# The last batch's values stored inside the attention that follows, and the norm's pieces moved within the first attention

**Profile.** The page is one execution under the profiler, slowest core; times in us unless marked ns, Lnnn a source line. Parts: engine busy times, 40 slices in busy tenths (PEclk is TensorE's granted clock), DMA queues, the critical chain, the costliest instruction groups (busy, mean ns, idle before and its releaser), DMA issues. The chain is left out here.

```text
span 2916.0 us, 53545 instructions
## 1 busy us (share of the span) xinstructions
PE 2709.1 (93%) x20504; PEld 1972.1 (68%) x20504; DVE 1813.4 (62%) x3076; ACT 1310.8 (45%) x2505; POOL 1586.8 (54%) x1452
## 2 busy tenths in 40 slices
PE   7999699999998899969999999999986998899999
PEld 6888577777776688845665666656644765678777
DVE  5443478777774766347767767767737886453453
ACT  1212265556664444226666666666652433222222
POOL 0000388888886655218888888888874775000000
PEclk9999799999999999979999999999997999899999
DMA  6554355444444677322232232232214331412211
GB/s 243 211 214 160 105 146 134 128 136 124 135 133 124 234 255 255 150 88 75 80 84 75 79 85 75 78 85 75 78 44 132 105 105 44 151 46 99 94 37 36
DMA packets 209694, 345.18 MB, mean 118 GB/s; under 512 B 33137, under 2 KB 117745, under 8 KB 209442
## 3 DMA queue, kind: packets, MB, share of 16 engines
q1 hardware_dynamic: 209442, 341.78, 37.6%
HBM read 213.72 MB, written 126.88 MB: 117 GB/s over the span
## 5 line engine op out<-in xcount | busy, mean ns | idle before, releaser
L941 DVE TENSOR_REDUCE cross_shift<-cross_mx 128x1 f32<-128x1024 f32 x512 | 590.2, 1210 | 128.4 <-PE cross_mx L647 128.4
L818 ACT ACTIVATE cross_weights<-cross_et 128x512 f32<-128x512 f32 x1024 | 536.9, 600 | 213.0 <-PE cross_et L703 206.2
L883 POOL TENSOR_TENSOR cross_chain<-cross_chain,cross_weights 128x1024 f32<-128x1024 f32 x192 | 456.0, 2410 | 0.0
L937 DVE CUSTOM_DVE_ANT_0 self_mx<-self_mx,self_tri 128x128 f32<-128x128 f32 (+7 forms) x512 | 373.0, 781 | 63.0 <-PE self_mx L647 56.2
L818 ACT ACTIVATE self_weights<-self_et 128x512 f32<-128x512 f32 x576 | 300.7, 604 | 205.2 <-PE self_et L703 205.1
L647 PE MATMUL cross_mx<-cross_k_stack,cross_q_stack 97*128 97x512 f32 x1024 | 366.0, 440 | 20.8 <-DMA cross_k_stack<-len_mask 19.3
L883 POOL TENSOR_TENSOR cross_chain<-cross_weights 128x1024 f32<-128x1024 f32 x128 | 312.4, 2441 | 132.5 <-ACT cross_weights L818 132.4
L873 POOL TENSOR_TENSOR self_pair<-self_weights 128x896 f32<-128x896 f32 (+3 forms) x256 | 335.4, 1332 | 0.0
L703 PE MATMUL cross_et<-cross_q_stack,cross_k_stack 99*128 99x512 f32 x1024 | 331.5, 404 | 0.8 <-ACT cross_weights L818 0.6
L647 PE MATMUL self_mx<-self_k_stack,self_q_stack 97*128 97x512 f32 (+3 forms) x768 | 223.7, 374 | 40.5 <-DMA self_k_stack<-len_mask 28.2
L647 PEld LDWEIGHTS cross_mx<-cross_k_stack,cross_q_stack 97*128 97x128 f32 x1024 | 166.4, 192 | 130.4 <-DVE cross_shift L941 68.8
(11 more groups left out here) (272 smaller groups left out, 4834.8 us busy)
## 6 DMA issues: line engine op xcount, KB each, us to landing
self_k_stack<-k_split SPq DMA_DIRECT2D x192, 128.0 KB
self_q_stack<-q_split SPq DMA_DIRECT2D x192, 128.0 KB
cross_k_stack<-k_split SPq DMA_DIRECT2D x192, 128.0 KB
cross_q_stack<-q_split SPq DMA_DIRECT2D x192, 128.0 KB
proj_raw<-in_xt SPq DMA_DIRECT2D x16, 1024.0 KB, 8.3
v_heads<-proj_v_batch SPq DMA_DIRECT2D x8, 2048.0 KB, 7.9
q_split<-proj_stage0hi SPq DMA_DIRECT2D x16, 512.0 KB, 2.8
q_split<-proj_stage0lo SPq DMA_DIRECT2D x16, 512.0 KB, 4.4
```

The lines of the kernel that those rows point to most:

```text
L818: act.activation(pt[n % 2][buffer][:, at:at + width], bank_of(n, k)[:, 0:width], ACT.Exp, scale=SCALE)\
L883: pool.tensor_tensor(chain[n % 2][c][:, :], so_far[:, :], pt[n % 2][i][:, :], ALU.add).then_inc(sum_done, 1)
L937: dve.tensor_tensor_reduce(out=scores(n, j, 0, end), in0=scores(n, j, 0, end), in1=tri_sb[:, S - end:S], scale=-1.0, scalar=3e38, op0=ALU.add,
L941: dve.tensor_reduce(out, scores(n, j, 0, S), AX.X, ALU.max, negate=True).then_inc(mx_read, 1)
```

**Starting point.**

| what | value |
|---|---|
| median of 3 runs | 2917.2 us (2915.72 to 2918.79) |
| the profiled execution | 2917.94 us, span 2916.0 us |
| TensorE busy | 2709.1 us, 93% of the span |
| VectorE / ScalarE / GpSimd busy | 62% / 45% / 54% |
| mean granted TensorE clock | 0.965 |
| 306 to 323 us: TensorE busy | 0.08 of 17.00 us |
| 1260 to 1279 us: TensorE busy | 0.32 of 19.00 us |

**Reference program.**

```python
z  = _mha(x, x, Wq1, Wk1, Wv1, mask0, causal=True)
x1 = _layernorm(x + z, ln1_g, ln1_b)
mask1 = 1.0 - jnp.all(x1 == 0, axis=2, keepdims=True).astype(x1.dtype)
z  = _mha(x1, context, Wq2, Wk2, Wv2, mask1, causal=False)
x2 = _layernorm(x1 + z, ln2_g, ln2_b)
...
# in _mha, for each batch and head
lengths = jnp.sum(energy[:, :, 0, :] != 0, axis=-1)
energy  = jnp.where(cols[None, None, None, :] >= lengths[:, :, None, None], -jnp.inf, energy)
score   = jax.nn.softmax(energy / jnp.sqrt(dk), axis=-1)
out     = jnp.einsum('bhst,bhtk->bhsk', score, V) * m
```

**Modification.** The buffer `v_batch` and its semaphore are moved out of the projections, to the whole program. The last batch's values are no longer stored at a projection's end; the attention that follows stores them in four pieces of four heads, in its heads 2 to 5, and waits for them before it loads head 48. In `proj1` the length mask is stored before the values. In `self`, the norm's DMAs of a head are issued ahead of the two rows of maxima of the next head; the load of a tile's `z` goes one head later than that of its `x`; the transpose of the finished tile goes from five heads after the tile's start to seven, that of the denominators from head 18 to 19; both stand ahead of the second half of the values and of the row's transpose. In `proj2`, `turn_den` follows the first feature block.

```diff
 project, batch():
-                sp.wait_ge(v_done, NC * (b + 1))
-                sp.dma_start(v_heads...[b, :, :, :], vb[:, :, :]).then_inc(v_out, 16)
                 sp.wait_ge(mrow_done, b + 1)
                 sp.dma_start(len_mask...[b, :, :], f32(mrow[:, :])).then_inc(mrow_out, 16)
+                if not last:
+                    sp.wait_ge(v_done, NC * (b + 1))
+                    sp.dma_start(v_heads...[b, :, :, :], vb[:, :, :]).then_inc(v_out, 16)
...
-            sp.wait_ge(v_out, 16 * B)
             sp.wait_ge(mrow_out, 16 * B)

 attend, bank_order():
-                    if k == FIRST and n + 1 < HEADS:
-                        yield "row", n + 1
-                    if k == FIRST and norm and n == 18:
+                    if k == FIRST and norm and n == 19:
                         yield "den", 0
                     if k == FIRST and beside(n, 0) is not None:
                         yield "z", beside(n, 0)
-                    if k == FIRST and beside(n, 5) is not None:
-                        yield "x1", beside(n, 5)
+                    if k == FIRST and beside(n, 7) is not None:
+                        yield "x1", beside(n, 7)
+                    if k == FIRST and n + 1 < HEADS:
+                        yield "row", n + 1
 attend, sync:
             def load(n):
                 u = n % RING
+                if n == (B - 1) * H:
+                    sp.wait_ge(stored.stored, 16 * (B - 1 + PIECES))
...
+            def store_values(i):
+                heads = slice(i * H // PIECES, (i + 1) * H // PIECES)
+                rows = v_heads.rearrange("(b h) p f -> b p h f", h=H)[B - 1, :, heads, :]
+                sp.dma_start(rows, stored.rows[:, heads, :]).then_inc(stored.stored, 16)
...
 norm_rows(n):
-                if n == 17:
+                if n == 18:
                     ...  (load of the denominators)
+                if beside(n, -1) is not None:
+                    load_z(beside(n, -1))
                 if beside(n, -2) is not None:
-                    load_tile(beside(n, -2))
+                    load_x(beside(n, -2))
...
                 if n >= 2:
                     store(n - 2)
+                if 2 <= n < 2 + PIECES:
+                    store_values(n - 2)
+                if norm:
+                    norm_rows(n)
                 if n + 1 < HEADS:
                     max_rows(n + 1)
-                if norm:
-                    norm_rows(n)
 attend, tensor, causal_head(n):
                 exp_block(n, 4)
+                turn_norm(n)
                 if n:
                     values(n - 1, 1)
                 if n + 1 < HEADS:
                     turn_max(n + 1)
-                turn_norm(n)
 attend, vector:
+                if norm:
+                    norm_early(n)
                 if n + 1 < HEADS:
                     max_rows(n + 1)
-                if norm:
-                    norm_early(n)
 norm_project:
-            store_values(B - 1)
...
-            sp.wait_ge(v_out, 16 * B)
...
                         if b == 0 and j == 0 and h == 0:
+                            turn_den()
                             turn_keep(0, 1)
...
             pe.wait_ge(ready, 2)
-            turn_den()
             turn_keep(0, 0)
```

More of the change, by code:

```diff
@@ L100, in _, with project @@
                     sp.sem_clear(sem)
-def project(nc, stage, q_src, kv_src, key_mask, wq, wk, wv, sel, iota, scr):
+def project(nc, stage, q_src, kv_src, key_mask, wq, wk, wv, sel, iota, scr, values):
     q_split, k_split, v_heads, len_mask = scr
@@ L114, in project @@
         st = [[s.sb(f"stage{i}{t}", [P, S], F32R) for t in ("hi", "lo")] for i in range(2)]
-        vb = s.sb("v_batch", [P, H, NC * DK])
+        vb, v_out = values.rows, values.stored
         keep = s.sb("keep", [P, S]) if key_mask is not None else None
@@ L146, in project @@
         staged_out = [s.sem(f"staged_out{i}") for i in range(2)]
-        v_out = s.sem("v_out")
         mrow_out = s.sem("mrow_out")
@@ L187, in batch @@
                     load_source(b + 1, 1)
-                sp.wait_ge(v_done, NC * (b + 1))
-                sp.dma_start(v_heads.rearrange("(b h) p f -> b p h f", h=H)[b, :, :, :], vb[:, :, :]).then_inc(v_out, 16)
                 sp.wait_ge(mrow_done, b + 1)
                 sp.dma_start(len_mask.rearrange("(b h) t -> b h t", h=H)[b, :, :], f32(mrow[:, :])).then_inc(mrow_out, 16)
+                if not last:
+                    sp.wait_ge(v_done, NC * (b + 1))
+                    sp.dma_start(v_heads.rearrange("(b h) p f -> b p h f", h=H)[b, :, :, :], vb[:, :, :]).then_inc(v_out, 16)
             load_w(0)
@@ L380, in _, with attend @@
                 batch(b, b == B - 1)
-def attend(nc, stage, causal, ident, tri, scr, z_t, den, norm=None):
+def attend(nc, stage, causal, ident, tri, scr, z_t, den, stored, norm=None):
     q_split, k_split, v_heads, len_mask = scr
@@ L420, in attend @@
     FIRST = half_end[HALVES // 2 - 1]
+    PIECES = 4
     BASE = {20 + 5 * c: c for c in range(NC)} if norm else {}
@@ L437, in attend @@
         s = Space(nc, ctx, stage)
+        s.sems.append(stored.stored)
         qst = [s.sb(f"q_stack{i}", [P, S], F32R) for i in range(RING)]
@@ L584, in store, with load_z, load_x @@
                 sp.dma_start(den[n, :].rearrange("(r x) -> r x", r=HPG), acc_sb[n % 2][0:P:DK, 2 * P:]).then_inc(z_out[n % 2], 16)
-            def load_tile(c):
+            def load_z(c):
+                wait(sp, y_done, c)
+                sp.dma_start(z[:, :, :], z_t[0, :, row_block(c, True)].rearrange("(g p) s -> p g s", p=P)).then_inc(z_in, 16)
+            def load_x(c):
                 if c >= 2:
@@ L591, in load_tile @@
                 sp.dma_start(x[c % 2][:, :], norm.x_rows[0, c * P:(c + 1) * P, :]).then_inc(x_in[c % 2], 16)
-                wait(sp, y_done, c)
-                sp.dma_start(z[:, :, :], z_t[0, :, row_block(c, True)].rearrange("(g p) s -> p g s", p=P)).then_inc(z_in, 16)
             def norm_rows(n):
@@ L667, in turn_norm @@
             def turn_norm(n):
-                if norm and n == 18:
+                if norm and n == 19:
                     pe.wait_ge(den_in, 16)
@@ L681, in turn_norm @@
                     last.then_inc(z_turned, 1)
-                c = beside(n, 5)
+                c = beside(n, 7)
                 if c is not None:
@@ L951, in norm_early @@
             def norm_early(n):
-                if n == 18:
+                if n == 19:
                     dve.wait_ge(den_turned, 1)
@@ L1030, in _ @@
                     norm_late(n)
+@dataclass
+class Values:
+    rows: object
+    stored: object
 @dataclass
@@ L1073, in tile_after, with norm_project @@
     return None if isinstance(b, int) and b == B - 1 else (b + 1, c + ahead - NC)
-def norm_project(nc, stage, ident, first, z_t, den, kv_src, wk, wv, sel, iota, scr):
+def norm_project(nc, stage, ident, first, z_t, den, kv_src, wk, wv, sel, iota, scr, values):
     q_split, k_split, v_heads, len_mask = scr
@@ L1129, in norm_project @@
         counted, length_done, mrow_done = s.sem("counted"), s.sem("length_done"), s.sem("mrow_done")
-        v_done, v_out, mrow_out = s.sem("v_done"), s.sem("v_out"), s.sem("mrow_out")
+        v_done, mrow_out = s.sem("v_done"), s.sem("mrow_out")
         staged_out = [s.sem(f"staged_out{i}") for i in range(2)]
@@ L2336, in _ @@
                 sp.wait_ge(ident_in, 16)
-        project(nc, "proj1", xt, xt, None, wq1, wk1, wv1, sel, iota, scr)
+        v_batch = s.sb("v_batch", [P, H, NC * DK])
+        values = [Values(v_batch, s.sem(f"v_out{i}")) for i in range(2)]
+        project(nc, "proj1", xt, xt, None, wq1, wk1, wv1, sel, iota, scr, values[0])
         with ExitStack() as kept:
@@ L2343, in build @@
                                t.sb("w_hi", [P, ND, D], F32R), t.sb("w_lo", [P, ND, D], F32R))
-            attend(nc, "self", True, ident_sb, tri, scr, z_t, den, first)
-            norm_project(nc, "proj2", ident_sb, first, z_t, den, ctxt, wk2, wv2, sel, iota, scr)
-        attend(nc, "cross", False, ident_sb, tri, scr, z_t, den)
+            attend(nc, "self", True, ident_sb, tri, scr, z_t, den, values[0], first)
+            norm_project(nc, "proj2", ident_sb, first, z_t, den, ctxt, wk2, wv2, sel, iota, scr, values[1])
+        attend(nc, "cross", False, ident_sb, tri, scr, z_t, den, values[1])
         mlp(nc, "mlp", ident_sb, x1_rows, z_t, den, keep0, keep1, (g2, s2, g3, s3), w1, b1, w2, b2, x3_rows)
```

**After the run.** The kernel now needs 0.57% less time.

Over eight runs each the kernel went from 2918.64 us (2915.72 to 2930.01) to 2904.25 us (2896.63 to 2914.47), a ratio on record of 0.9943 with a 95% interval of 0.9927 to 0.9959 (the two medians alone give 0.9951, inside the interval). The profiled execution took 2902.5 us; its span is 2900.5 us, against 2916.0 us before.

A forecast was written before the change was run, and what follows sets the result against it. TensorE, busy 93% of the span, was taken as the bound, with time won only where it stands still. The terms 14 + 5 - 1 + 1 gave 19 to 20 us, so 2897 us, range 2887 to 2908.

The forecast's parts named there:

- The stage ends: Ends of both projections: with the store moved, SyncE's waits there go, 7.2 + 6.9, about 14 us gained.
- The values' pieces: Stores of the values in heads 2 to 5 should fit, with perhaps 1 us lost.
- The norm within the first attention: Norm's tiles in the first attention: TensorE's eight waits for keys, 10.8 us together; half counted as gain, 5 us.
- The denominators behind the first feature block: Second projection's start: denominators' arrival hides behind a feature block, but VectorE's reciprocal comes later; 1 us gained.
- The sum, 2897 us: Whole kernel: 14 + 5 - 1 + 1 = 19 to 20 us gained, so 2897 us.
- The strongest way to the other side: Attention heads: norm issues and value pieces delay rows of maxima, costing 28 us, ending at 2931 us; slower 0.03.

**Why the prediction was right in its direction and too high in its gain.**

The main cause of the measured gain is the end of both projections. Before, all engines stood still there until 2 MB of values were in DRAM; after, they are stored while the attention computes. The stretch from the last copy of values to the attention's first score matmul fell from 17.34 to 9.16 us and from 19.24 to 11.68 us, 15.7 us together; the two profiled executions differ by 15.5 us. With this move alone the kernel took 0.9954 of the time before (0.9938 to 0.997), with all moves 0.9943 (0.9927 to 0.9959).

- *The stage ends, forecast 14 us, the queue's wait for the store:* right, measured 15.7 us. No other engine had work there, so the next stage starts earlier by the whole of that wait. The store's own issue, 0.37 us at each end, goes with it; where the other 0.9 us come from is open.
- *The values' pieces, forecast a loss of 1 us:* right in kind and about in size. The five heads from head 4 on took 42.97 us before and 44.65 us after, 1.7 us more. With the stores alone they took 43.68 us, 0.7 us more. The difference goes with a wait of TensorE of 1.05 us in head 4 for the row of maxima, which the queue issued behind a piece and, since the norm's DMAs now go ahead of the row, behind a load of the norm's weights. In the one run with the denominators' transpose put back first this wait was 2.0 us and the head 13.19 us long. In the cross-attention the pieces cost nothing that the heads' times show.
- *The norm within the first attention, forecast a gain of 5 us, half of the 10.8 us of waits for keys:* this is the step that failed. The keys' waits did go, and nearly whole, to 0.8 us, but the attention took 600.28 us against 600.40, and with these moves alone the kernel took 1.0008 (0.9994 to 1.0022) of the time before. The prediction looked for the loss in the queue, in rows of maxima that come late; those waits are 3.3 us after the whole change, and with these moves alone no such row is among TensorE's longer waits. The larger part is on ScalarE, which the prediction left out. The change puts the turned tile ahead of the second half of the values on TensorE, so that copying it overlaps them; yet ScalarE's program takes the copy of the accumulators first, and that one waits for those values. The tile's copy started 2.9 us after its transpose, the low part and the row came after it, and the energy matmul that reuses the tile's bank waited 1.3 to 1.5 us for each of eight tiles, 10.7 us in sum. With ScalarE's two copies exchanged this wait is gone, the attention takes 583.57 us, and the kernel 2888.5 us, 0.9884 (0.9862 to 0.9906) of the time before. The tile's copy must be in line ahead of what waits for the values: the accumulators' copy starts at 573.61 us and the tile's only behind it, at 574.10 us, though the tile had been transposed since 571.8. The Trainium skill, "TensorE: Matmul & The Clock Gate", in the section on the architectural detail of the array, says that ScalarE and VectorE are strict FIFO, first in, first out. This trace agrees, by the two starts just given.
- *The denominators behind the first feature block, forecast a gain of 1 us:* not settled. TensorE starts earlier, after 8.40 us of idle time in place of 12.00, but VectorE's reciprocal starts 14.9 us after the attention's last copy in place of 13.1 us. The stage took 337.59 us against 337.03. In other runs with the old order it took 338.1 to 341.6 us, the longer ones at a lower granted clock (0.86 against 1.00, from 60 to 80 us into the stage), and 337.6 us in the one other run with the new order.
- *The sum, 2897 us:* the terms add up to 19 us, so that the forecast, 20 us under the 2917.2 us of the kernel before, is rounded up. The medians differ by 14.4 us, and 2904.25 us is in the range. Of the 7 us between, 1.4 are that the kernel before took 2918.64 us in the series with the result. The rest is in the main the 5 us that the norm's moves didn't give, less the 1.7 us that the stage ends gave above their forecast. That these two errors go against each other is luck; that the range held is not luck alone, since the stage ends are most of the sum. The strongest way to the other side, rows of maxima late by 28 us, named a real cost, of 3.3 us of waits; the longest of them, 1.8 us, stood in a head of 12.00 us.

**What to carry to other kernels.**

A store that ends a stage can cost its whole landing time if the stage's barrier waits for it, here some 8 us for 2 MB; keep its buffer alive and let the next stage store it in pieces. When a piece of work is moved forward on one engine, go through the program of every engine that takes part in it: a piece that stays behind another in an in-order engine, where that one waits for what was overtaken, undoes the move. A move that takes away one wait and shows no gain has made another; list the new waits before it is given up, since here exchanging two calls was worth as much again as the change itself (0.9943 to 0.9884 of the time before).

**What the runs showed of the hardware.**

A short wait of TensorE can cost more than twice its length. In the first attention, seven of the eight heads in which a tile of the norm is turned take 8.37 to 8.40 us where TensorE doesn't wait for it, at a granted clock of 1.00, the 2.4 GHz level. With a wait of 1.3 us for the tile some of these heads are 9.92 us long, at 1.00, and others 11.50 us with the same wait, where the granted clock over the head is 0.85, so that part of it ran at the 1.2 GHz level. The kernel before had it as well, in heads where keys were late:

```profile
648.13:660.64 12.51, 10.24 (x111) 7.60 (x111) 6.72 (x18) 5.82 (x13) 8.50 (x15) 0.86 0.42 114
```

How many heads fall differs from profile to profile, with the same code in these heads: none of the eight tiles' heads in the profile after, five with the norm alone moved, seven with the denominators first. With the waits gone, by ScalarE's two copies exchanged, the four runs lie between 2884.76 and 2889.67 us, where eight of the changed kernel lie between 2896.63 and 2914.47. That the falls make up this spread was not tested.
